# A state-space block between two feed-forward blocks: step sizes by one Softplus activation, h three deep, sums and turns six places behind the scans

### Which function is being tuned?

```python
x = x + 0.5 * ffn(layernorm(x))          # first feed-forward block
x = x + scan(layernorm(x))               # selective state-space block
x = x + 0.5 * ffn(layernorm(x))          # second feed-forward block, same weights

def ffn(x):                              # x_prev: x one step earlier in time
    xr = mu_r * x + (1 - mu_r) * x_prev
    xk = mu_k * x + (1 - mu_k) * x_prev
    return sigmoid(xr @ W_r) * (square(relu(xk @ W_k)) @ W_v)

def scan(x):                             # N = 16 states for each of 512 channels
    dt_r, B, C = split(x @ x_proj_w.T + x_proj_b)
    dt = softplus(dt_r @ dt_proj_w.T + dt_proj_b)
    # h[t] = exp(dt[t] * A) * h[t-1] + dt[t] * x[t] * B[t];  y[t] = sum over n of C[t, n] * h[t, :, n]
```

### What was edited?

The step sizes are one activation, Softplus, read from the bank in each of the four D pieces; Abs, Relu, Exp, the phase with four Ln and the addition on GpSimd are gone. The buffer in which the keys were kept becomes the buffer of the gate; the space goes to a third buffer of h. So a key waits for the gate of the block before to be used, and a gate waits for the key to be split. All of K1 stands at the head of the phases. Sums and turns of h both stand six phases behind the scans (sums four before). The statistics of the first layer norm start one slot later (STATS_SLOT).

```diff
 BG = 2
+H_DEEP = 3
...
 AHEAD = 1
-SUM_LATER = 4
+SUM_LATER = 6
...
-ORDER = (some("K1", 0, 3) + some("R1", 0, 0, 1, 2, 3)
+ORDER = (some("K1", 0, 0, 1, 2, 3) + some("R1", 0, 0, 1, 2, 3)
...
          + some("T1", -1, 0) + some("V2", 2, 0) + some("T1", -1, 1) + some("V2", 2, 1)
-         + some("T1", -1, 2) + some("V2", 2, 2) + some("T1", -1, 3) + some("V2", 2, 3)
-         + some("K1", -1, 0, 1, 2))
+         + some("T1", -1, 2) + some("V2", 2, 2) + some("T1", -1, 3) + some("V2", 2, 3))
...
 PE_STEPS = {"T": 1, "Z": 1, "K": DG, "R": DG, "V": 3 * DG, "P": DG, "C": 1, "D": 1}
-ACT_STEPS = {"T": 2, "Z": 1, "K": 3, "R": 1, "V": 0, "P": 2, "C": 1, "D": 2}
-LATER = dict(T=0, Z=1, K=1, R=1, V=0, P=1, C=0, D=0, mix=1)
-LOGARITHMS = 4
-STATS_SLOT = 9
+ACT_STEPS = {"T": 2, "Z": 1, "K": 3, "R": 1, "V": 0, "P": 2, "C": 1, "D": 1}
+LATER = dict(T=0, Z=1, K=1, R=1, V=0, P=1, C=0, D=1, mix=1)
+STATS_SLOT = 10
...
         read_at[p, k] = at
-        if p == "D":
-            at = place(act, at + 1, "E", k, 0)
-        if (p, k) == ("D", DG - 1):
-            at += LOGARITHMS
-            act[at % PHASES].insert(0, (at // PHASES, "L", 0, 0))
-            give_pool(at, "dt", 0)
...
         carry = sb("carry", [P, 2, 2, DG])
-        relu = sb("relu", [P, DG, T])
...
         gate = sb("gate", [P, TT, D])
+        key = gate
...
         dbx = sb("dbx", [P, 2, DG, T])
-        h = sb("h", [P, 2, DG, T])
+        h = sb("h", [P, H_DEEP, DG, T])
...
         x_added = sem("x_added")
-        exp_done = sem("exp_done")
-        log_done = sem("log_done")
-        dt_ready = sem("dt_ready")
...
             return min(2 * j + 3, chunks + j)
+        ffns = sorted(((kind, j) for kind in range(2) for j in range(chunks)), key=lambda of: ffn_number(*of))
...
-            def step_sizes(it, j):
-                for g in range(DG):
-                    pool.wait_ge(log_done, after(DG * j + g + 1))
-                    pool.tensor_tensor(dt[:, j % 2, g], dt[:, j % 2, g], relu[:, g], ALU.add).then_inc(
-                        dt_ready, 1)
...
                 pool.wait_ge(rounded, after(DG * ffn_number(KIND[which], j) + k + 1))
-                pool.tensor_tensor(key_low[:, k].bitcast(F32R), relu[:, k], key_high[:, k], ALU.subtract).then_inc(
+                pool.tensor_tensor(key_low[:, k].bitcast(F32R), key[:, k], key_high[:, k], ALU.subtract).then_inc(
...
                 for g in range(DG):
-                    pool.wait_ge(dt_ready, after(DG * j + g + 1))
+                    pool.wait_ge(*read_through(it, j, "D", g))
...
             def save_state(j, n):
-                pool.tensor_tensor(state[:, n, :], h[:, n % 2, :, T - 1], ones[:], ALU.mult).then_inc(saved, 1)
+                pool.tensor_tensor(state[:, n, :], h[:, (N * j + n) % H_DEEP, :, T - 1], ones[:], ALU.mult).then_inc(saved, 1)
...
                             scale_and_shift(it, j, KIND[what[1]])
-                        if what == "dt":
-                            step_sizes(it, j)
...
                 if n == 0:
-                    act.wait_ge(dt_ready, after(DG * j + g + 1))
+                    act.wait_ge(*read_through(it, j, "D", g))
...
                             act.wait_ge(scratch_in, at)
-                    if what == "K" and k == 0 and KIND[piece[1]] == 0:
-                        if (at := after(DG * j)) is not None:
-                            act.wait_ge(dt_ready, at)
-                    if what == "D" and k == 0:
-                        last = ffn_number(1, j - 2) if j >= 2 else ffn_number(0, j)
-                        act.wait_ge(key_split, after(DG * (last + 1)))
...
                 elif what == "K" and step == 0:
-                    act.activation(relu[:, k], src, ACT.Relu).then_inc(free, 1)
+                    if (which := ffns.index((KIND[piece[1]], j))) > 0:
+                        kind, before = ffns[which - 1]
+                        act.wait_ge(*read_through(it, before, f"V{kind + 1}", k))
+                    act.activation(key[:, k], src, ACT.Relu).then_inc(free, 1)
...
                     act.wait_ge(squared, after(DG * ffn_number(KIND[piece[1]], j) + k + 1))
-                    act.copy(key_high[:, k].bitcast(F32R), relu[:, k]).then_inc(rounded, 1)
+                    act.copy(key_high[:, k].bitcast(F32R), key[:, k]).then_inc(rounded, 1)
...
                     act.wait_ge(*read_through(it, j, piece, k))
-                    act.activation(relu[:, k], relu[:, k], ACT.Square).then_inc(squared, 1)
+                    act.activation(key[:, k], key[:, k], ACT.Square).then_inc(squared, 1)
                 elif what == "R":
+                    act.wait_ge(key_split, after(DG * ffn_number(KIND[piece[1]], j) + k + 1))
...
                         free, 1)
-                elif what == "D" and step == 0:
-                    act.activation(dt[:, j % 2, k], src, ACT.Abs)
                 elif what == "D":
-                    act.activation(relu[:, k], src, ACT.Relu).then_inc(free, 1)
+                    act.activation(dt[:, j % 2, k], src, ACT.Softplus).then_inc(free, 1)
...
                                bias=shift[:, kind, t:t + 1]).then_inc(normed[kind], 1)
-            def exponential(it, j, g):
-                act.wait_ge(*read_through(it, j, "D", g))
-                act.activation(dt[:, j % 2, g], dt[:, j % 2, g], ACT.Exp, scale=-1.0).then_inc(exp_done, 1)
-            def logarithms(it, j):
-                for g in range(DG):
-                    act.wait_ge(exp_done, after(DG * j + g + 1))
-                    act.activation(dt[:, j % 2, g], dt[:, j % 2, g], ACT.Ln, bias=1.0).then_inc(log_done, 1)
...
                     for piece, k, step, j in it.due(act_share[phase]):
-                        if piece == "E":
-                            exponential(it, j, k)
-                        elif piece == "L":
-                            logarithms(it, j)
-                        elif piece[0] == "N":
+                        if piece[0] == "N":
...
-                    if (at := after(TT * (N * j + n - 1))) is not None:
+                    if (at := after(TT * (N * j + n - H_DEEP + 1))) is not None:
                         dve.wait_ge(h_turned, at)
-                    if (at := after(N * j + n - 1)) is not None:
+                    if (at := after(N * j + n - H_DEEP + 1)) is not None:
...
                 dve.wait_ge(dec_ready, after(N * DG * j + unit + 1))
-                dve.tensor_tensor_scan(h[:, n % 2, g], dec[:, unit % 2], dbx[:, n % 2, g],
+                dve.tensor_tensor_scan(h[:, (N * j + n) % H_DEEP, g], dec[:, unit % 2], dbx[:, n % 2, g],
...
-            def turn_h(it, j, m, t):
-                unit = m * TT + t
+            def turn_h(it, j, unit):
+                m, t = divmod(unit, TT)
...
                     ins = pe.transpose(h_tok[:, unit % 2, g * P:(g + 1) * P],
-                                       h[:, m % 2, g, t * P:(t + 1) * P], eye[:])
+                                       h[:, (N * j + m) % H_DEEP, g, t * P:(t + 1) * P], eye[:])
...
                 for phase in range(PHASES):
-                    n, unit = phase // 4, phase % 4
-                    if n and it.has(1):
-                        turn_h(it, it.i - 1, n - 1, unit)
-                    if n == 0 and it.has(2):
-                        turn_h(it, it.i - 2, N - 1, unit)
+                    if phase >= SUM_LATER and it.has(1):
+                        turn_h(it, it.i - 1, phase - SUM_LATER)
+                    if phase < SUM_LATER and it.has(2):
+                        turn_h(it, it.i - 2, phase - SUM_LATER + PHASES)
...
```

### Where does the old version spend its time?

One profiled execution on the slowest core, in us unless ns is written; L12 is line 12 of the kernel. 1 busy time (PEld: TensorE's weight loads), 2 busy tenths in 40 slices (PEclk: granted clock), 3 DMA queues, 4 the chain that ended last, 5 costly groups with the idle time before them and its releaser, 6 DMA issues. The chain is left out here.

```text
span 4670.9 us, 53883 instructions
## 1 busy us (share of the span) xinstructions
PE 4037.4 (86%) x17664; PEld 2493.5 (53%) x17664; DVE 4481.1 (96%) x5729; ACT 2974.2 (64%) x4899; POOL 3508.6 (75%) x2188
## 2 busy tenths in 40 slices
PE   5788988988998888988988988988988988988866
PEld 3455555555555555555555555555555555555544
DVE  1899999999999999999999999999999999999995
ACT  3566766666766666766666766666766666766653
POOL 2777777787887777887787877777877777877773
PEclk8799999999999999999999999999999999999978
DMA  1011110111110111110111110111110111110110
GB/s 67 28 41 46 50 48 30 50 49 47 51 51 28 50 46 50 50 50 29 50 46 50 50 46 33 50 46 50 51 46 32 50 46 51 50 46 33 41 41 23
DMA packets 73304, 209.42 MB, mean 45 GB/s; under 512 B 6273, under 2 KB 6529, under 8 KB 72642
## 3 DMA queue, kind: packets, MB, share of 16 engines
q1 hardware_dynamic: 73026, 205.98, 12.7%
HBM read 171.35 MB, written 34.60 MB: 44 GB/s over the span
## 5 line engine op out<-in xcount | busy, mean ns | idle before, releaser
L434 POOL TENSOR_TENSOR dbx<-u,b_all 128x2048 f32<-128x2048 f32 x512 | 2332.8, 4556 | 0.1
L471 ACT ACTIVATE dec<-dt,neg_a 128x512 f32<-128x512 f32 x2048 | 1416.8, 692 | 1394.8 <-DVE h L602 1373.3
L602 DVE TENSOR_TENSOR_SCAN h<-dec,state,dbx 128x512 f32<-128x512 f32 x1536 | 1957.4, 1274 | 5.8 <-POOL dbx L434 5.0
L703 PEld LDWEIGHTS h_tok<-eye,h 128*128 128x128 f32 x8192 | 1013.0, 144 | 1415.4 <-DVE h L602 644.7
L703 PE MATMUL h_tok<-eye,h 128*128 128x128 f32 x8192 | 1293.7, 282 | 472.6 <-DVE h L602 401.1
L618 DVE SCALAR_TENSOR_TENSOR xs<-h_tok,bc_tok,xs 128x512 f32<-128x512 f32 x2048 | 1493.0, 729 | 10.7 <-PE h_tok L703 10.0
L753 PE MATMUL ring<-mixed,w_k 128*128 128x512 f32 x2048 | 1007.1, 606 | 39.2 <-DVE mixed L652 39.2
L753 PE MATMUL ring<-w_r,mixed 128*128 128x512 f32 x2048 | 993.6, 594 | 0.0
L602 DVE TENSOR_TENSOR_SCAN h<-dec,dbx 128x512 f32<-128x512 f32 x512 | 621.7, 1215 | 14.3 <-ACT dec L471 12.6
L392 POOL TENSOR_TENSOR xs<-xs,gated 128x512 f32<-128x512 f32 x256 | 326.9, 1283 | 333.6 <-DVE gated L666 330.4
L753 PEld LDWEIGHTS ring<-mixed,w_k 128*128 128x128 f32 x2048 | 351.7, 195 | 261.8 <-issue 259.1
(11 more groups left out here) (54 smaller groups left out, 3017.3 us busy)
## 6 DMA issues: line engine op xcount, KB each, us to landing
b_all<-scratch_b SPq DMA_DIRECT2D x256, 512.0 KB, 3.7
xs<-in_x SPq DMA_DIRECT2D x32, 1024.0 KB, 5.3
out_y<-xs SPq DMA_DIRECT2D x32, 1024.0 KB, 5.4
w_k<-in_wk_t SPq DMA_DIRECT2D x1, 1024.0 KB
w_r<-in_wr_t SPq DMA_DIRECT2D x1, 1024.0 KB
h<-in_wv_t SPq DMA_DIRECT2D x1, 1024.0 KB
scratch_b<-bc_t SPq DMA_DIRECT2D x64, 16.0 KB
w_x<-in_xp_t SPq DMA_DIRECT2D x1, 192.0 KB
```

The lines of the kernel that those rows point to most:

```text
L434: pool.tensor_tensor(dbx[:, n % 2], u[:], b_n, ALU.mult).then_inc(dbx_ready, 1)
L471: act.activation(dec[:, unit % 2], dt[:, j % 2, g], ACT.Exp, scale=neg_a[:, g, n:n + 1]).then_inc(dec_ready, 1)
L602: dve.tensor_tensor_scan(h[:, n % 2, g], dec[:, unit % 2], dbx[:, n % 2, g], 0.0 if j % PER_BATCH == 0 else state[:, n, g:g + 1], ALU.mult ...
L703: ins = pe.transpose(h_tok[:, unit % 2, g * P:(g + 1) * P], h[:, m % 2, g, t * P:(t + 1) * P], eye[:])
```

### What were the times without the change?

| | before |
|---|---|
| median of 3 runs (lowest to highest) | 4674.96 us (4674.61 to 4677.0) |
| the profiled execution: its time, its span | 4672.72 us, 4670.9 us |
| VectorE (DVE) busy | 4481.1 us, 96% of the span |
| TensorE (PE) busy | 4037.4 us, 86% |
| GpSimd (POOL) busy | 3508.6 us, 75% |
| ScalarE (ACT) busy | 2974.2 us, 64% |
| mean granted clock of TensorE | 0.965 |

### Faster or slower?

The edit cost 3.2% of the run time.

| | before | after |
|---|---|---|
| median (lowest to highest) | 4675.0 us (4674.61 to 4677.0) | 4826.0 us (4821.94 to 4827.93) |
| ratio, 95% interval | 1 | 1.032 (1.030 to 1.034) |
| span of the profiled execution | 4670.9 us | 4824.3 us |
| VectorE busy | 4481.1 us | 4486.8 us |
| ScalarE busy | 2974.2 us | 2958.4 us |

What follows compares the result with a forecast made beforehand. The prediction took VectorE to bound the kernel. To the 4675 us before it added 235 us lost to table loads and took off some 15 us for an earlier first scan, stating 4890 us, range 4740 to 4960.

Steps and rivals of the forecast that it cites:

- slower as the likely direction: Whole kernel: slower by over 0.2% had chance 0.79, within 0.2% 0.06, faster by over 0.2% 0.15.
- 235 us forecast for the loads: Softplus's table loads on ScalarE: six per chunk make VectorE lose 7.3 us per chunk, 235 us over 32 chunks.
- the account of ScalarE's stretch: ScalarE, first decay's start to fourth's end: six loads, four decays, four Softplus and three normalisations need 15.3 us.
- The time after which VectorE wants the fourth decay: VectorE without mixing: it wants the fourth decay 0.64 + 4 x 1.83 = 8.0 us after the first could start.
- The start: Ahead of the first scan: a shorter way to it gives back some 15 us, an estimate.
- I count nothing: Third h buffer, later turns, addition taken from GpSimd: they shorten waits VectorE doesn't have, so nothing is counted.
- The rival: ScalarE: Softplus shares Exp's table, no load left, only the start is shorter, 4660 us; faster by over 0.2% had 0.15.

### Why was the prediction right, and what it sized too high?

The prediction gave 4890 us, with 4740 to 4960 us as the range, and slower as the likely direction; the kernel took 4826 us, 151 us more than before. The terms of the prediction add up to 4675 + 235 - 15 = 4895 us, 5 us above the time that it states.

**The main cause: Softplus lies in another table than Exp, and the switches stand where VectorE has only a scan and a sum to a phase.** The step sizes of a chunk fall into three successive phases of ScalarE with a decay (Exp) in each, so six table loads of 1.28 us come in a row with them, and VectorE, which was full, waits for three decays: 1.02, 1.90 and 2.48 us in the chunk that was read, 173.1 us over the span against 13.4 us before. With Relu in the place of Softplus and nothing else touched the loads were gone and the kernel took 4664.0 us. So the loads are worth 162 us of the time after the change, and beside that the rest of the change costs nothing. The kernel before also had a pair of loads in each chunk, around four Ln, and lost nothing by it: there VectorE mixed and gated between its scans, and the decay after the loads was done 1.1 us before its scan.

**The size: 235 us forecast for the loads, 162 us measured.** The step that was too large is the account of ScalarE's stretch, 15.3 us from the start of the first decay to the end of the fourth. The trace has it from 2255.96 to 2269.41 us, 13.45 us. Three normalisations of 0.80 us were counted in, but in the chunk that was read they ran before this stretch, and one Tanh of 0.59 us was left out: 15.3 - 2.4 + 0.6 = 13.5. The time after which VectorE wants the fourth decay, 8.0 us, held: 13.45 - 8.0 = 5.4 us, which is the sum of the three waits. The prediction took 7.3 us. And it is 31 chunks, not 32: the first one's step sizes come before any scan. 31 x 5.4 = 167 us, near the 162 us measured.

**The start.** Some 15 us were estimated for a shorter way to the first scan; it began 16.7 us earlier (119.6 against 136.4 us).

**"I count nothing" for the third buffer, the later turns and the addition taken from GpSimd.** The reason given was that VectorE has no waits that these parts could shorten. In the kernel before that was nearly so (10.0 us of waits for turned h over the span), and no time speaks against it: without loads all these parts and the earlier start together gave 11.8 us, less than the start alone. But the loads made VectorE wait, and then the reason was gone. With Softplus put alone into the kernel before, sums still four phases behind the scans, the kernel took 4887.4 us, 212 us more than before; the rest of the change took 61 us of them off again, where the prediction counted 15 us for the start alone. The changed kernel with its sums put back to four phases behind took 4878.1 us, so 52 us of this come with the later sums. With the sums there, a third buffer of h changed nothing (4878.1 against 4877.8 us with two). So of the 64 us by which the forecast was too high, the larger part is this term, if Softplus is counted first: 212 us against the 235 us forecast for it, and 61 us against 15 us for the rest. If Softplus is counted last, all of it is the size (162 against 235 us).

More than half of the 52 us are waits of VectorE for TensorE. With sums four phases behind VectorE waited 35.6 us for turned h, with six 6.1 us. In a chunk read with four, TensorE stood idle for 2.88 us, its granted clock fell to 0.57 on average over the 5 us in which VectorE then waited 1.21 us for it, and this was 30 us after the last late decay. That the low clock causes all of these waits is not shown.

**The rival,** that Softplus shares the table with Exp and the kernel takes 4660 us, is what the kernel with Relu in its place shows (4664.0 us); in this kernel Softplus does not share it, by the 188 loads in the trace.

The Trainium skill, in "ScalarE: Activation LUTs", section "Table sets: the hidden batching unit", says: "Batch activation calls by **set**, not by function." The trace agrees: with the four Softplus side by side and 64 loads in place of 188 the kernel took 4722.2 us. The same page of the Trainium skill, in "What ACT_TABLE_LOAD costs", puts a switch at 1283 ns for the load and about 1380 ns for draining the engine. Here the load took 1283 ns, and the next activation began 0.01 us after its end (from 2257.19 + 1.28 to 2258.48 us); no such drain shows beside it, and the measurement decides.

### What carries over to other kernels?

One activation in place of four and an addition is no gain if its table isn't the one that is loaded: count the switches by the order in which the engine gets its work, not the instructions. An engine that is 61% busy can still be the one that is waited for; read what the full engine has in hand at the place where the burst will stand, and put the burst where it does more between two of its waits (no run here moved the three pairs of loads to such a place; the one pair of the kernel before stood there and cost nothing). What distance between producer and consumer is worth depends on who is late: sums six and not four phases behind the scans came with 52 us less beside the loads, while without loads the whole change gave no more than its earlier start.

### What was unexpected of the hardware?

A switch of tables cost only its 1.28 us: activations of 0.60 us started 0.01 us after one load and were followed by the next load 0.02 us after their end.

When the four Softplus were put together, the wait changed its engine. Their later place and the load before them delayed the read of a bank; TensorE stood 1.60 us before the product that needed the bank, turned h only behind it, and VectorE waited 1.48 us for that turned h.

With sums four phases behind the scans, late decays came with a lower clock of TensorE. With Softplus alone in the kernel before, TensorE idled for 5.95 us of a chunk while VectorE waited for decays; its granted clock was 0.61 on average in the next 5 us, and VectorE then waited for turned h. The mean over the span was 0.940, against 0.965 before the change. With sums six phases behind it was 0.973 although the decays were late.
